# Four 32-column tiles in place of two 64-column tiles for the PV product, the softmax sums and the output projection of an attention layer

## The edit

PV, the sums and the projection are split into four column tiles of 32 instead of two of 64. A tile of the PSUM output now belongs to one pair (h, hp), and the depth of 64 is done in two halves `e`, which lie side by side in the columns. The sums have 256 columns instead of 512, and so have the logarithm, the exponential and the two corrections. Wout is loaded in eight transfers, in the new order of the rows.

```diff
-                for h in range(2):
-                    last = pe.matmul(outp[rows(h), :], vb[:, place(m)[1], kt, :], pt[kt][:, h, :],
-                                     start=(kt == 0), stop=(kt == TILES - 1))
+                for e in range(2):
+                    for h in range(2):
+                        for hp in range(PAIRS):
+                            last = pe.matmul(outp[quarter(h, hp), e * QB:(e + 1) * QB], vb[:, place(m)[1], kt, e * QUARTER:(e + 1) * QUARTER],
+                                             pt[kt][:, h, hp * QB:(hp + 1) * QB], start=(kt == 0 and e == 0), stop=(kt == TILES - 1 and e == 1))
...
                     for h in range(2):
-                        last = pe.matmul(sums_of(n)[rows(h), :], c["ones_square"][:, 0:DH], term[:, h, :],
-                                         start=(k == 0), stop=(k == len(terms) - 1))
+                        for hp in range(PAIRS):
+                            last = pe.matmul(sums_of(n)[quarter(h, hp), 0:QB], c["ones_square"][:, 0:QUARTER], term[:, h, hp * QB:(hp + 1) * QB],
+                                             start=(k == 0), stop=(k == len(terms) - 1))
...
                 for t in range(2):
-                    for hp in range(PAIRS):
-                        for s in range(2):
-                            at = hp * QB + t * P + s * DH
-                            last = pe.matmul(sums_of(n)[rows(s), t * P:(t + 1) * P], ot[:, at:at + DH], wout[:, PAIRS * g + hp, :],
-                                             start=(hp == 0), stop=(hp == PAIRS - 1))
+                    for e in range(2):
+                        for s in range(4):
+                            at = e * QB + t * P + s * QUARTER
+                            last = pe.matmul(sums_of(n)[s * QUARTER:(s + 1) * QUARTER, t * P:(t + 1) * P], ot[:, at:at + QUARTER], wout[:, 2 * g + e, :],
+                                             start=(e == 0), stop=(e == 1))
...
-                act.activation(rinv, sums_of(n), ACT.Ln).then_inc(log_made, 1)
+                act.activation(rinv, sums_of(n)[:, 0:QB], ACT.Ln).then_inc(log_made, 1)
...
+                at = sums_of(n)[:, 0:QB]
...
-                    dve.tensor_tensor(sums_of(n), sums_of(n), rinv, ALU.mult).then_inc(fix_made, 1)
+                    dve.tensor_tensor(at, at, rinv, ALU.mult).then_inc(fix_made, 1)
...
-                dve.tensor_tensor(ot, ot, sums_of(n), ALU.mult).then_inc(ot_made, 1)
+                both = ot.rearrange("p (e q) -> p e q", e=2)
+                dve.tensor_tensor(both, both, over_mid(sums_of(n)[:, 0:QB], 2), ALU.mult).then_inc(ot_made, 1)
```

More of the change, by code:

```diff
@@ L44 @@
 QB = 2 * P
+QUARTER = P // 4
 WIDE = PAIRS * QB
@@ L215, in first_layer @@
         ot = work[:, 3 * UW:3 * UW + WIDE]
-        rinv = work[:, 3 * UW + WIDE:4 * UW]
+        rinv = work[:, 3 * UW + WIDE:3 * UW + WIDE + QB]
         def spare(k):
@@ L373, in rows, with quarter @@
             return slice(h * DH, (h + 1) * DH)
+        def quarter(h, hp):
+            first = QUARTER * (PAIRS * h + hp)
+            return slice(first, first + QUARTER)
         def place(m):
@@ L407, in sync_part @@
             sp.dma_start(rawi[:, 2 * HID1:3 * HID1], a["L1_ffn_w_down"]).then_inc(r_in, 16)
-            sp.dma_start(wout[:, :, :], a["L0_attn_Wout"].rearrange("(h p) d -> p h d", p=P)).then_inc(wout_in, 16)
+            quarters = a["L0_attn_Wout"].rearrange("(g b h e p) d -> h b e p g d", g=GROUPS, b=PAIRS, h=2, e=2)
+            for h in range(2):
+                for hp in range(PAIRS):
+                    for e in range(2):
+                        sp.dma_start(wout[quarter(h, hp), :, :].rearrange("p (g e) d -> p e g d", e=2)[:, e, :, :], quarters[h, hp, e]).then_inc(wout_in, 16)
             for dst, src in small:
@@ L752, in project_out @@
                 pe.wait_ge(ot_made, n + 1)
-                pe.wait_ge(wout_in, 16)
+                pe.wait_ge(wout_in, 16 * 4 * PAIRS)
                 for t in range(2):
-                    for hp in range(PAIRS):
-                        for s in range(2):
-                            at = hp * QB + t * P + s * DH
-                            last = pe.matmul(sums_of(n)[rows(s), t * P:(t + 1) * P], ot[:, at:at + DH], wout[:, PAIRS * g + hp, :],
-                                             start=(hp == 0), stop=(hp == PAIRS - 1))
+                    for e in range(2):
+                        for s in range(4):
+                            at = e * QB + t * P + s * QUARTER
+                            last = pe.matmul(sums_of(n)[s * QUARTER:(s + 1) * QUARTER, t * P:(t + 1) * P], ot[:, at:at + QUARTER], wout[:, 2 * g + e, :],
+                                             start=(e == 0), stop=(e == 1))
                 last.then_inc(y_made, 1)
@@ L1365, in correct @@
             def correct(n, step):
+                at = sums_of(n)[:, 0:QB]
                 if step == 0:
                     dve.wait_ge(rinv_made, n + 1)
-                    dve.tensor_tensor(sums_of(n), sums_of(n), rinv, ALU.mult).then_inc(fix_made, 1)
+                    dve.tensor_tensor(at, at, rinv, ALU.mult).then_inc(fix_made, 1)
                 else:
                     dve.wait_ge(fix_made, 2 * n + 1)
-                    dve.scalar_tensor_tensor(out=sums_of(n), in0=sums_of(n), scalar=2.0, in1=rinv, op0=ALU.subtract, op1=ALU.mult).then_inc(fix_made, 1)
+                    dve.scalar_tensor_tensor(out=at, in0=at, scalar=2.0, in1=rinv, op0=ALU.subtract, op1=ALU.mult).then_inc(fix_made, 1)
             def scale(n):
```

## The computation

```python
qg = q.reshape(b, g, hg, n, d)                 # g = 4 groups, hg = 4 heads, d = 64
dots = jnp.einsum('bghqd,bgkd->bghqk', qg, k) * scale
attn = jax.nn.softmax(dots, axis=-1)
out = jnp.einsum('bghqk,bgkd->bghqd', attn, v)
out = out.transpose(0, 3, 1, 2, 4).reshape(b, n, g * hg * d)
return out @ Wout
```

## Where the time went without the edit

| | |
|---|---|
| median time (3 runs) | 818.08 us (816.73 to 818.39) |
| time of the profiled execution | 816.64 us |
| its span | 814.9 us |
| TensorE (PE) busy | 786.2 us, 96% of the span |
| VectorE (DVE) busy | 636.0 us, 78% |
| GpSimd (POOL) busy | 590.7 us, 72% |
| ScalarE (ACT) busy | 524.8 us, 64% |
| granted clock of TensorE | 1.0 |

### One profiled run, no edit

How to read it: one execution, slowest core, us unless ns; L and a number is a source line. 1 busy time by engine, 2 the same in 40 slices (tenths; PEclk the granted TensorE clock), 3 DMA queues, 4 the chain that set the end, 5 groups by cost and what they waited for, 6 DMA issues and landing times.

```text
span 814.9 us, 14296 instructions
## 1 busy us (share of the span) xinstructions
PE 786.2 (96%) x5022; PEld 475.7 (58%) x5022; DVE 636.0 (78%) x1156; ACT 524.8 (64%) x957; POOL 590.7 (72%) x385
## 2 busy tenths in 40 slices
PE   6998999999999999999899999999999999999988
PEld 5664455555555555467544555555555554988877
DVE  6998888888888788376877888887888876678874
ACT  3875566676667776668656766666777766554622
POOL 2777777888888888946567888778988787355940
PEclk9999999999999999999999999999999999999999
DMA  6000000000000000000000000000000002200001
GB/s 184 5 2 1 0 2 2 1 1 1 1 1 2 1 2 1 1 1 1 1 1 2 1 1 1 2 1 2 1 1 1 2 1 53 57 1 2 2 0 52
DMA packets 49889, 8.10 MB, mean 10 GB/s; under 512 B 42518, under 2 KB 48410, under 8 KB 49818
## 3 DMA queue, kind: packets, MB, share of 16 engines
q1 hardware_dynamic: 48954, 7.05, 5.5%
q10 hardware_dynamic: 864, 0.13, 0.1%
HBM read 5.99 MB, written 1.05 MB: 9 GB/s over the span
## 4 chain that ended last, share of the span: by engine, by line
PE 83%; DVE 9%; issue 2%; ACT 2%; POOL 2%; DMA 1%; SPq 1%; DVEq 0%; POOLq 0%; ACTq 0%
PE psum L730 29%; PE psum L715 22%; PE psum L695 11%; PE psum L745 4%; PE psum L758 3%; DVE part L1286 2%; PE psum L581 2%; PE psum L583 1%; PE psum L582 1%; PE psum L1973 1%; PE psum L1896 1%; PE psum L1943 1%; PE psum L674 1%; PE psum L1930 1%; DVE ql L1272 1%
## 5 line engine op out<-in xcount | busy, mean ns | idle before, releaser
L550 POOL TENSOR_TENSOR space<-space 128x1024 f32<-128x1024 f32 x160 | 381.9, 2387 | 23.7 <-ACT space L979 5.7
L979 ACT ACTIVATE space<-psum 128x512 f32<-128x512 f32 x512 | 264.1, 606 | 37.2 <-PE psum L715 36.3
L730 PE MATMUL psum<-space,vb 128*64 128x512 f32 x1024 | 247.5, 605 | 2.1 <-ACT space L979 2.1
L1286 DVE TENSOR_REDUCE part<-psum 128x2 f32<-128x1024 f32 x150 | 183.0, 1220 | 30.3 <-PE psum L695 30.3
L730 PEld LDWEIGHTS psum<-space,vb 128*64 128x64 f32 x1024 | 62.5, 136 | 120.4 <-issue 61.4
L555 POOL TENSOR_TENSOR space<-space 128x1024 f32<-128x1024 f32 x30 | 71.8, 2392 | 78.0 <-DVE space L1304 78.0
L695 PE MATMUL psum<-kh,qh 64*128 64x512 f32 x512 | 119.1, 453 | 4.7 <-DVE part L1286 4.7
L1282 DVE TENSOR_REDUCE part<-psum 128x1 f32<-128x512 f32 x106 | 73.2, 691 | 51.5 <-PE psum L695 51.5
L715 PE MATMUL psum<-qh,kh 64*128 64x512 f32 x512 | 105.8, 395 | 0.0
L695 PEld LDWEIGHTS psum<-kh,qh 64*128 64x128 f32 x512 | 49.9, 183 | 95.8 <-DVE part L1286 58.4
L715 PE MATMUL psum<-qh,kl 64*128 64x512 f32 x512 | 105.3, 389 | 0.0
(11 more groups left out here) (265 smaller groups left out, 1146.4 us busy)
## 6 DMA issues: line engine op xcount, KB each, us to landing
ql<-nmx SPq DMA_DIRECT2D x256, 0.5 KB, 2.0
wproj<-in_L_ffn_W SPq DMA_DIRECT2D x4, 256.0 KB, 3.3
out<-x SPq DMA_DIRECT2D x3, 256.0 KB, 2.0
x<-in_L_attn_x SPq DMA_DIRECT2D x2, 256.0 KB, 4.3
wproj<-in_L_attn_Wq SPq DMA_DIRECT2D x1, 512.0 KB, 6.6
x<-in_L_attn_x SPq DMA_DIRECT2D x1, 512.0 KB, 7.5
wout<-in_L_attn_Wout SPq DMA_DIRECT2D x1, 512.0 KB, 6.9
w1s<-in_L_ffn_W SPq DMA_DIRECT2D x2, 256.0 KB, 2.8
```

The lines of the kernel that those rows point to most:

```text
L550: pool.tensor_tensor(to, pt[0] if u == 1 else to, pt[u], ALU.add)\
L730: last = pe.matmul(outp[rows(h), :], vb[:, place(m)[1], kt, :], pt[kt][:, h, :], start=(kt == 0), stop=(kt == TILES - 1))
L979: act.activation(pt[kt][:, h, :], key_scores[kt % 2][h], ACT.Exp).then_inc(exp_made, 1)
L1286: dve.tensor_reduce(to[:, half, :], scores.rearrange("p (h k) -> p h k", h=2), AX_X, ALU.max, negate=True)\
```

## Measured

New time over old: 0.9832, so faster.

The changed kernel takes 803.67 us (median of 4 runs, 803.57 to 803.91) against 818.2 us before (816.73 to 818.39): ratio 0.9832, 95% interval 0.9820 to 0.9844, or 14.5 us less. Nineteen later runs of the kernel before, on the chip of the experiments, have a median of 817.1 us (816.56 to 818.73). Thirteen of these nineteen have a mean granted clock of 1.000 and a median of 816.9 us, six have 0.998 and 818.4 us, and the changed kernel's four runs are all at 1.000, so that at the same clock the gain is 13.2 us. The two profiled executions, both at 1.000, have spans of 814.9 and 801.8 us, 13.1 us apart.

A forecast was written before the change was run, and what follows sets the result against it. The prediction took TensorE, busy for 96% of the span, as the bound. Sums 15 us less, PV 3 and projection 2 more, inverses 2 less made about 12 us less: 806 us, range 799 to 838.

The forecast's parts named there:

- TensorE is the bound: Where the change acts, TensorE is busy for 96% of the span, so a longer or shorter matmul moves the end equally.
- The sums lose half their stream: Sum matmuls on TensorE: half the columns streamed, 0.43 us less for each of 36 terms, some 15 us in all.
- PV, the product of the values with the exponentials: PV on TensorE: four times the records at half the length, 247.5 us stay, perhaps 3 us more for joints.
- The condition behind it, that four tiles run at a time as two did: Column tiles on TensorE: the terms assume four overlap as two do now; if only two overlapped, far worse.
- The projection, 2 us more: Projection on TensorE, 33.5 us: twice the records at the old length, one start every 33 ns, 2 us allowed.
- The inverses of the sums, off TensorE's path: Shorter logarithms and corrections: off TensorE's path except in each batch's last slot, where 1 us or 2 is gained.
- The sum, about 12 us: Whole kernel: 15 - 3 - 2 + 2, about 12 us less.
- the allowances of together 5 us for PV and the projection: Extra TensorE time allowed: perhaps 3 us for PV's joints between shorter records and 2 us for the projection's doubled records.
- The rival: PV and projection: TensorE keeps 65 ns per record, costing 19 and 33 us more, about 857 us; any slowdown 0.24.

The follow-up runs named there:

- run 24: Not a run's label: a verb, TensorE had "run 24 products of 40 columns" just before the 48 products, with sums and inverses put back to the old widths.

## Looking back

### Why the prediction was right

The main cause: the products with ones that sum the exponentials had streamed 512 columns through two tiles of 64, and stream 256 through four tiles of 32. Their busy time fell from 36.6 to 21.5 us, and TensorE, busy for 96% of the span, passes most of that on. With these products made for both column halves again and all else left as changed, the kernel took 816.6 us, against 803.7 changed and 817.1 to 818.2 before.

- **TensorE is the bound, so that a shorter product moves the end by as much**: right for 25 of the 30 slots (a slot is one group of four heads and 256 queries), of which a usual one went from 17.46 to 16.98 us, but not for the other five. There another engine's work ends last: in four VectorE's row maximum, in the fifth the steps ahead of the routing of the experts. One of the five went from 17.47 to 17.52 us, with TensorE now idle for 0.26 us. At 0.48 us each this keeps back some 2.4 us, which the prediction put at nothing: it took the share of busy time for that of every slot, though in three of the five TensorE had been idle for 0.3 to 0.9 us in the kernel before.
- **The sums lose half their stream, 0.43 us for each of 36 terms, 15 us in all**: the records show 15.1 us. What came through to the end is less: 12.9 us by the run in which they are made for both column halves again.
- **PV, the product of the values with the exponentials, "perhaps 3 us more"**: mis-sized; it is busy for 247.5 us before and 247.1 after. The shorter records leave no joints that cost time. The condition behind it, that four tiles run at a time as two did, is borne out: 32 records take the 1.94 us that eight took.
- **The projection, 2 us more**: mis-sized; 33.5 became 33.9 us, with twice the records. One record starts every 33 ns in the mean (33.9 us by 1024). With the sums and the inverses put back to the old widths, so that PV and the projection alone were in quarters, the kernel took 818.6 us, ratio 1.0010 (0.9999 to 1.0021) to before, and at the same granted clock 817.0 against 816.9 us.
- **The inverses of the sums, off TensorE's path, 1 or 2 us at the batches' last slots**: right in place, and in size at the lower end. With logarithm, exponential and corrections over 512 columns again and the rest as changed, the kernel took 805.2 us, 1.5 more, of which about 1 us is theirs; a usual slot kept its length, and in the last slot TensorE waited 0.5 us longer for the two corrections.
- **The sum, about 12 us**, came out at 14.5 by the medians, and at 13.2 at the same granted clock. That it came so near is in part luck: the allowances of together 5 us for PV and the projection were not needed, and the unforeseen 2.4 us in the five slots, with about 1 us less from the inverses, took most of that back.
- **The rival, that TensorE cannot start records faster than the old projection's one in 65 ns**, fell: with twice the records the projection starts one every 33 ns. The 65 ns were no floor.

The Trainium skill, TensorEngine Tiling (Array Packing), section Key Properties, says that different tiles can load weights and multiply in parallel; the trace agrees for four tiles of 32 columns, with 32 PV records of 382 ns within 1.94 us, where two tiles had eight records of 605 ns in the same time. Its section Theoretical Speedup names up to a factor of 4 for 32 columns, against up to 2 for 64; here the factor from 64 to 32 was 1.7 for a term of sums (1.03 to 0.61 us), since about 0.17 us of filling and draining stays (an estimate: 1.03 us less twice the 0.43 us in which the records of one tile follow one another), and 1.0 for PV, whose stationary columns are all needed.

### What to carry to other kernels

Narrower column tiles help where each column of the stationary operand says the same thing, as ones in a sum over partitions: four tiles of 32 then need half the stream of two tiles of 64. Where the stationary columns are all needed, as in PV, they bring nothing of themselves, but here PV and the projection were moved to them for 0.1 us, so that their layout fits a neighbour that does gain. Look slot by slot before multiplying a gain by the number of slots: those in which another engine ends last give it back. Here it was five of 30, and in three of them TensorE was idle for 0.3 to 0.9 us in the profile of before.

### What the runs showed of the hardware

- Four column tiles of fp32 products start a record every 33 ns in the mean, in trains of 32 records that each stream 128 columns, weight loads included. A load of 32 columns is recorded at 110 ns and one of 64 at 136 or 137 ns; PV, with four times the loads, is busy for 247.1 us against 247.5.
- Two products in a row on one tile do not hold up the other tiles: with PV's halves one after the other, eight records began within 0.30 us. Starts in the program's order, one stream to a tile, would have let about two begin, by an estimate: a record streams for some 0.21 us, half of the 0.43 us that one of twice the length takes on two tiles. The Trainium skill, TensorE: Matmul & The Clock Gate, in its part on packing small matmuls, says that matmuls keep strict program order in start and end; this trace differs for fp32 products on different column tiles, if the order of the program's loops is still that in which they reach the engine, which no run here shows.
- VectorE's two additions of 128 x 512, which take 1.29 us in a usual slot, took 2.65 us in one in which a GpSimd addition of 128 x 1024 ran beside them for 1.50 us, and 2.16 us in the kernel before, where it ran beside them for 1.01 us: they are longer by about the time in which both run. VectorE's row maxima beside the same GpSimd additions keep their 0.69 us.
- With the sums and the inverses put back to the old widths, the profiled execution had a granted clock of 0.66 from 765 to 770 us, behind the attention, so for a part of these 5 us it was the lower of the two levels (1.2 and 2.4 GHz). The 48 products there took 7.23 us in place of 5.60. Just before, TensorE had waited 0.20 us and run 24 products of 40 columns. It did the same in the kernel before, where the clock stayed at 1.00, so why it fell is not shown.
